# Second attention in pairs of chunks, with six sets of exponentials and key products split by context piece

**Trace summary.** How to read it: one execution, slowest core, us unless ns; L and a number is a source line. 1 busy time by engine, 2 the same in 40 slices (tenths; PEclk the granted TensorE clock), 3 DMA queues, 4 the chain that set the end, 5 groups by cost and what they waited for, 6 DMA issues and landing times.

```text
span 177.0 us, 3925 instructions; the slowest of 8 cores (176.7 to 177.0 us)
## 1 busy us (share of the span) xinstructions
PE 172.5 (97%) x1600; PEld 137.4 (78%) x1600; DVE 119.5 (68%) x337; ACT 91.9 (52%) x145; POOL 39.9 (23%) x45
## 2 busy tenths in 40 slices
PE   7999999999999999999999999999999999999994
PEld 7788876487877798998999987888788864337993
DVE  0486887789999996849863176865788467796000
ACT  3473565378984699590972425643698700102220
POOL 0007987738850090000400020001000002000000
PEclk9999999999999999999999999999999999999999
DMA  5999999600000593989828999939200079600000
GB/s 158 210 293 329 337 340 223 173 5 2 4 0 0 143 287 99 238 223 311 263 56 228 259 283 306 273 116 220 49 4 4 7 220 265 194 0 0 4 0 17
DMA packets 14387, 27.19 MB, mean 154 GB/s; under 512 B 767, under 2 KB 11441, under 8 KB 13346
## 3 DMA queue, kind: packets, MB, share of 16 engines
q1 hardware_dynamic: 13866, 26.59, 52.8%
q10 hardware_dynamic: 504, 0.35, 1.0%
HBM read 26.88 MB, written 0.06 MB: 152 GB/s over the span
## 4 chain that ended last, share of the span: by engine, by line
PE 91%; DVE 4%; ACT 2%; issue 2%
PE psum L720 15%; PE psum L823 11%; PE psum L1108 6%; PE psum L834 6%; PE psum L1082 6%; PE psum L770 6%; PE psum L1006 6%; PE psum L902 5%; PE psum L916 5%; PE psum L702 5%; PE psum L784 3%; PE psum L732 3%; PE psum L1020 3%; PE psum L853 2%; PE psum L743 2%
## 5 line engine op out<-in xcount | busy, mean ns | idle before, releaser
L474 POOL TENSOR_TENSOR k_r<-k_var,minus_half 125x4 f32<-125x4 f32 x12 | 14.1, 1174 | 19.2 <-DVE k_var L1209 19.1
L720 PE MATMUL psum<-w_hi,ctx_hi 128*125 128x512 f32 x40 | 16.7, 418 | 0.0
L770 PE MATMUL psum<-kT_hi_lo,qT_hi 128*112 128x500 f32 x48 | 16.5, 401 | 0.2
L1253 DVE CUSTOM_DVE_ANT_0 probs<-psum,mask 112x500 f32<-112x500 f32 x24 | 15.7, 674 | 0.4 <-issue 0.4
L720 PE MATMUL psum<-w_hi,ctx_lo 128*125 128x512 f32 x40 | 15.8, 395 | 0.0
L720 PE MATMUL psum<-w_lo,ctx_hi 128*125 128x512 f32 x40 | 15.8, 394 | 0.0
L823 PE MATMUL psum<-probsT,v 125*128 125x224 f32 x64 | 14.3, 357 | 0.0
L559 ACT ACTIVATE k_sq<-k_tok 125x512 f32<-125x512 f32 x12 | 7.6, 633 | 12.2 <-DVE k_tok L1190 12.1
L591 ACT ACTIVATE probs<-probs,s_neg_max 112x1500 f32<-112x1500 f32 x8 | 12.3, 1546 | 2.3 <-DVE s_neg_max L1258 2.3
L489 POOL TENSOR_SCALAR f_w_raw<-f_w_raw,w_scale 128x2048 f32<-128x2048 f32 x3 | 6.7, 2234 | 30.3 <-DVE w_scale L1183 30.3
L597 ACT COPY probsT<-psum 125x448 f32<-125x448 f32 x13 | 6.6, 533 | 13.2 <-PE psum L834 13.2
(11 more groups left out here) (250 smaller groups left out, 402.8 us busy)
## 6 DMA issues: line engine op xcount, KB each, us to landing
e_w<-in_e_w SPq DMA_DIRECT2D x5, 1024.0 KB, 9.2
e_w<-in_e_w SPq DMA_DIRECT2D x6, 768.0 KB, 13.0
wq<-in_L_Wq SPq DMA_DIRECT2D x1, 2048.0 KB, 15.2
wo<-in_L_Wo SPq DMA_DIRECT2D x4, 512.0 KB, 7.4
e_b<-in_e_b SPq DMA_DIRECT2D x2, 748.0 KB, 8.0
e_w<-in_e_w SPq DMA_DIRECT2D x2, 640.0 KB, 12.3
ctx_raw<-in_ctxT SPq DMA_DIRECT2D x5, 250.0 KB, 8.6
w_raw<-in_w_kv SPq DMA_DIRECT2D x4, 256.0 KB, 5.9
```

The costliest lines, as they stand in the source:

```text
L474: pool.tensor_tensor(r, kvar[:, c % SLOTS, :], mhalf[:CH, 0:NKV], ALU.pow).then_inc(kr_ready, 1)
L720: mm = pe.matmul(ps[2 * kv + c % 2][:CH, :], t[:, c // PC, kc, c % PC * CH:(c % PC + 1) * CH], w[:, kc, kv * NKV * HD:(kv + 1) * NKV * HD] ...
L770: mm = pe.matmul(ps[m % 3][:TT, 0:SB], qq[:, 2 * u:2 * u + 2, :].rearrange("p h s -> p (h s)"), kT[:, u // 2, part, n * SB:(n + 1) * SB], ...
L1253: dve.tensor_tensor_reduce(out=probs[:TT, u % 4, n * SB:(n + 1) * SB], in0=ps[m % 3][:TT, 0:SB], in1=mask[:TT, n * SB:(n + 1) * SB], scale ...
```

**Old kernel.**

- time, median of 3 runs: 179.53 us (179.3 to 179.88)
- profiled execution, its own time: 178.84 us
- its span, slowest core: 177.0 us
- granted TensorE clock: 0.999 to 1.0 on all cores
- TensorE busy: 172.5 us (97%)
- VectorE busy: 119.5 us (68%)
- ScalarE busy: 91.9 us (52%)
- share of the chain that ended last: PE 91%, DVE 4%, ACT 2%, issue 2%
- of it scores (L1006), values of the second layer (L902), its keys (L916): 6%, 5%, 5%

**Reference program.**

```python
q = proj(hs, Wq, bq, S); k = proj(at, Wk, bk, T); v = proj(at, Wv, bv, T)   # y = x @ W.T + b
scores = clip(einsum('bhsd,bhtd->bhst', q, k) / 4, -50, 50)
scores = where(attend, scores, -10000.0); scores = clip(scores, -50.0, 50.0)
probs = softmax(scores, axis=-1)
ctx = einsum('bhst,bhtd->bhsd', probs, v)
delta = ctx @ Wo.T + bo     # then scale, layer norm, gated add, router and 34 experts
```

**Modification.** The sets of exponentials grow from four to six; the two new ones lie over the first context pieces, so ScalarE waits for the last projections before it writes them. TensorE issues the scores of two chunks and then the values of two chunks. The sixth key block is copied and split after the second chunk's exponential and clamp, not after the first. Each key product of 500 columns over two pieces becomes two of 250 columns into the same bank.

```diff
-ESETS = 4
+ESETS = 6
+ESETS_OF_WO = 3
...
+        p_over_ctx = [at(f"p1_{n}", 2 * W0 + (n - ESETS_OF_WO - 1) * 2 * KC * QR, [2, KC * QR])[:, :, :] for n in range(ESETS_OF_WO + 1, ESETS)]
...
-        p = [at(f"p1_{n}", (n + 1) * 2 * KC * QR, [2, KC * QR])[:, :, :] for n in range(ESETS - 1)]
+        p = [at(f"p1_{n}", (n + 1) * 2 * KC * QR, [2, KC * QR])[:, :, :] for n in range(ESETS_OF_WO)]
...
+        p += p_over_ctx
...
             for c in range(NC):
-                if c == 1:
+                if c == 2:
                     keys1_high(5)
                 act.wait_ge(s1_done, c + 1)
+                if c == ESETS_OF_WO + 1:
+                    act.wait_ge(k1_done, 2 * NSB)
+                    act.wait_ge(v1_done, PAIRS)
                 if c >= ESETS:
                     act.wait_ge(pv1_done, c - ESETS + 1)
...
-                        mm = pe.matmul(ps[6 + i % 2][:, 0:SB].rearrange("p (j s) -> p j s", s=PW), w[:, kc, o * P:(o + 1) * P],
-                                       t[:, 2 * n:2 * n + 2, kc, :],
-                                       start=kc == 0 and m == 0, stop=kc == KC - 1 and m == 2)
+                        for j in range(2):
+                            mm = pe.matmul(ps[6 + i % 2][:, j * PW:(j + 1) * PW], w[:, kc, o * P:(o + 1) * P], t[:, 2 * n + j, kc, :],
+                                           start=kc == 0 and m == 0 and j == 0, stop=kc == KC - 1 and m == 2, skip_group_check=True)
...
-            for c in range(NC):
-                if c < NC - PSETS:
-                    scores1(c + PSETS)
+            for c in range(0, NC, 2):
+                for ahead in (c + PSETS, c + PSETS + 1):
+                    if ahead < NC:
+                        scores1(ahead)
                 values1_product(c)
+                values1_product(c + 1)
...
             for c in range(NC):
-                if c == 1:
+                if c == 2:
                     keys1_low(5)
```

**Effect.** The kernel needs nearly the same time, 0.45% less.

The time went from 179.37 us to 178.50 us (medians of 11 runs each); the ratio of the two is 0.9955 with a 95% interval of 0.9944 to 0.9966, a gain of 0.9 us by the medians and of 0.8 us by the ratio. The profiled execution took 178.75 us (178.84 before), with spans of 175.6 to 176.8 us on the eight cores (176.7 to 177.0 before).

The account below looks back on a forecast made before the run. TensorE was taken as the limit where the change acts; -1.1 us for turns, +0.2 for waits and +0.1 for split keys gave -0.8 us, from 179.53 to 178.7 us, range 178.0 to 179.5.

Parts of the forecast that it names:

- faster as the likely outcome: Whole kernel: chance 0.64 of faster by over 0.3%, 0.26 within 0.3%, 0.10 slower by over 0.3%.
- The cause, fewer turns between scores and values: Second attention, TensorE: four joined pairs, each saving about 0.28 us, take 1.1 us off the chain.
- a further chunk of values: Second attention, TensorE: each values chunk after the first in a row adds about 0.42 us instead of 0.52.
- The added sets of exponentials: Second attention: the further sets only make room and are worth nothing themselves.
- 0.1 us for the key products split in two: Key products, TensorE: 36 becoming 72 cost between nothing and 0.4 us, taken as 0.1.
- Its way to a slower kernel: Split key products cost 0.04 us more per pair, VectorE's side jobs hold up half the pairs: 180.2 us; slower, chance 0.10.
- 0.2 us of waits for a chunk that VectorE has not clamped yet: Second attention, chunks 3 to 6: VectorE's side jobs in a shorter stretch cost 0.2 us of waits for a clamped chunk.

**Why the prediction was right, and where it was not.**

The forecast was 178.7 us (-0.8), a range of 178.0 to 179.5 and faster as the likely outcome; measured were 178.50 us and a ratio of 0.9955 (0.9944 to 0.9966).

**The cause, fewer turns between scores and values: right, its size a little low.** The second attention goes through 12 chunks of context rows. TensorE makes the scores of a chunk and multiplies a chunk's exponentials with the values; with two chunks of each kind in a row it goes from values back to scores four times instead of eight. The forecast took 0.28 us a turn, 1.1 us in all. The chain shows 1.50 + 0.91 us for two chunks where they took 2.72, so 0.31 us a turn, 1.24 in all; the attention, from its first score product to the first expert product, fell from 24.54 to 23.28 us on cores that lose nothing to pauses. With only the order of TensorE put back (six sets, split keys and later key block kept) that stage was 24.55 to 24.56 us on every core and the kernel took 179.62 us, ratio 1.0002 (0.9994 to 1.0011): the pairs are the whole gain. The size was low because a further chunk of values was taken at 0.42 us from a group of three, and adds 0.39. In the kernel before, on core 0 (L1006 scores, L1020 values):

```profile
129.73 0.27 PE L1006 MATMUL psum<-q_blocks_lo,k1T_hi 64*125 64x224 f32 x2
129.93 0.59 PE L1020 MATMUL psum<-p,v 125*17 125x56 f32 x32
130.45 0.37 PE L1006 MATMUL psum<-q_blocks_hi,k1T_hi 64*125 64x224 f32 x2
130.66 0.27 PE L1006 MATMUL psum<-q_blocks_hi,k1T_lo 64*125 64x224 f32 x2
```

The last two score products and the first values product behind them start 0.20 us apart, where score products start 0.11 us apart two by two, and the second two score products behind values start 0.21 us after the first. The Trainium skill, in "TensorEngine Tiling (Array Packing)", Key Properties, says that a change of tiling mode, not just of tile, drains TensorE. Scores use tiles of 64 rows and values tiles of 32 columns, and these gaps agree with it; no run here separates the mode from the other differences of the two products.

**The added sets of exponentials are worth nothing: right.** With four sets of exponentials in SBUF instead of six and all else changed the kernel took 178.53 us, ratio 0.9939 (0.9924 to 0.9955). ScalarE waits 0.16 us for a set twice, and TensorE never for ScalarE.

**0.1 us for the key products split in two: near, 0.16 us measured** from the first value projection to the first score product (22.55 to 22.71 us); the split alone on the kernel before gave 179.67 us, ratio 1.0013 (1.0001 to 1.0024). The forecast's own steps, 0.22 us for one product and 0.23 to 0.24 for two halves, give 0.4 to 0.7 us over 36, not nothing to 0.4, so the 0.1 did not follow from them. Its way to a slower kernel, with dearer split products and half the gain lost, comes by its own terms to about 180.4 us, not 180.2; neither part of it came.

**0.2 us of waits for a chunk that VectorE has not clamped yet, at chunks 3 to 6: this step failed.** There is no such wait; core 0 steps by 1.50 and 0.91 us without a gap, and VectorE keeps up with 9.55 us in 12.3. About the same 0.2 us went for a cause that the forecast did not have: TensorE pauses at the end of a block of its code. These pauses cost 0 to 0.7 us by core; the mean of the attention over the eight cores is 23.49 us against 23.28 without a pause. The forecast of -0.8 us met the measured -0.87 us by luck in this part, a wrong term offset by a missing one. The stages add up to -1.26 + 0.16 + 0.21 = -0.89 us on the mean core; the time is that of the slowest core, so the agreement with -0.87 us is closer than this sum can claim.

**The split is more than the cost that was forecast.** Beside the pairs it helps: with the pairs and whole key products the kernel took 179.13 us, ratio 0.9978 (0.9968 to 0.9987), against 0.9955 with both. That is not the products' doing. With whole keys two starts of products late in the attention lie 0.8 to 1.5 us apart on every core (median of the stage 24.09 us); with 18 one-column products, 72 instructions, added at the very start and the keys still whole, the median is 23.55 us. The 72 instructions of the split move the end of a code block to a place where the pause is shorter or hidden behind the last exponential: one core of the kernel after starts a product there 0.2 us late and still takes 23.28 us. The kernel before pauses too, by up to 0.3 us, and hides it.

What stays open: the stages ahead of the second layer, which the change doesn't touch, ended within 0.3 us of each other on all cores in the one trace of before and within 1.2 us after. The change is not needed for that: with the split keys alone they also ended 1.2 us apart, and over 29 executions of the kernel before the spans of the cores differ by 0.8 us on average. What sets this spread, and what sets when a block of code is fetched, no run shows.

**What to carry to other kernels.**

When TensorE is the limit and alternates between two kinds of small products, count the turns: batching two of each kind was worth 0.31 us a turn, needed no more buffers than before (four sets of exponentials did as well as six), and could be read off the chain of the old kernel wherever two of a kind already stood in a row. When a stage runs many tiny products, look for idle time put down to "issue" in the middle of a group that has no wait, and compare it with the transfers of the instruction queue; there a change in the number of instructions far ahead moved the attention by 0.54 us, more than half of what the change under test was worth, so judge a rewrite by its stages on all cores, not by the total alone.

**What the runs showed of the hardware.**

TensorE can run out of code: that is read from the place of its pauses and the transfers beside them, as the profile names no releaser. In the second attention of the kernel after, two chunks are 48 instructions of scores and 128 of values in 2.41 us, so 256 instructions last 3.5 us; in the alternating order they took 2.72 us, so 256 lasted 4.0. The transfers of its instruction queue, 16 KB each (13 of them are 0.21 MB), follow each other at 3.3 to 4.3 us on the cores of the kernel after. Each pause among the values ended 1.2 to 1.6 us after such a transfer had ended: in the kernel after 1.30 us on core 3 and 1.46 us on core 7, with whole keys 1.44, 1.51 and 1.48 us on cores 0 to 2. A pause stayed at the same count of instructions from the start of the program, or 256 further on: at product record 1216 in the kernels before and after, with whole keys and with 72 instructions added to them, and at 1344 with 184 added to the change. The slower scores of core 3 of the kernel after (1.75 us instead of 1.50) begin 127 product records, or about one block, ahead of its pause. What TensorE does in the 1.2 to 1.6 us between the end of a transfer and its next instruction, the profile does not show. With the slower alternating order the attention takes 24.54 to 24.58 us on every core with the keys whole or split.

The Trainium skill, in "Runtime: NRT & Kernel Launch", Instruction fetch mechanics, says that the code comes in 16 KiB blocks of 256 instructions, fetched ahead in sequence, and that crossing a block is mostly hidden. The size and the place of the blocks agree with the traces: the transfers are of 16 KB, 72 instructions more or fewer moved the pause by 72, and pauses lie 256 instructions apart. But the crossing is not hidden in this stage: with whole keys one crossing kept TensorE idle for 1.15 us on core 0, and the stage was 0.8 us longer on the median core than without a pause.
